# Attention scores in two row halves of TensorE, with the values products spread between the groups

## What was changed

The bf16 parts are cut from nine products to six (48 rows), and the two passes are loaded to different halves of the rows: scores use rows 0 to 47, reversed scores rows 64 to 112 with the row of maxima. The products of the two passes are issued alternately, the waits of both passes in front. The mask product becomes two products of 64 rows. The values products of a unit are done during the next unit, one block of keys after each of groups 1, 3, 5 and 7; pt then has a buffer for each of two units. The turning of the sums (after group 9) and the division (after the last group) come a unit later.

```diff
-KR = 9 * DK
+KR = 6 * DK
+UP = 64
+MQ = 128
 ...
-                    for i in range(3):
-                        for m, rows in ((0, slice(3 * i, 3 * i + 3)), (1, slice(i, 9, 3))):
+                    for m, i, rows in ((0, 0, slice(0, 4, 3)), (0, 0, slice(5, 6)), (0, 1, slice(1, 5, 3)), (0, 2, slice(2, 3)),
+                                       (1, 0, slice(0, 3)), (1, 1, slice(3, 5)), (1, 2, slice(5, 6))):
 ...
-        q = k.sb("q", [KR + 1, 4, HG, L], BF16)
-        key = k.sb("key", [KR + 1, 4, HG, L], BF16)
+        q = k.sb("q", [UP + KR + 1, 4, HG, L], BF16)
+        key = k.sb("key", [UP + KR + 1, 4, HG, L], BF16)
-        pt = k.sb("pt", [P, 2, HG, L])
+        pt = k.sb("pt", [P, 2, HG, ROW])
 ...
                 for m, dst in ((0, q), (1, key)):
-                    sp.dma_start(dst[0:KR, hg, :, :], d["qk9"][m, bass.ds(i, 1), :, :, hg * HG:(hg + 1) * HG].rearrange("a c k h t -> (a c k) h t")).then_inc(ld[hg], 16)
+                    for lo in (0, UP):
+                        src = d["qk6"][m, bass.ds(i, 1), :, :, hg * HG:(hg + 1) * HG].rearrange("a c k h t -> (a c k) h t")
+                        sp.dma_start(dst[lo:lo + KR, hg, :, :], src).then_inc(ld[hg], 16)
 ...
-                for j in range(hn):
-                    h, lo = h0 + j, j * w
-                    nc.tensor.matmul(psA[:, bank, lo:lo + w], q[0:KR, slot, h, qt * P:(qt + 1) * P], key[0:KR, slot, h, 0:w], start=True, stop=False)
-                    ins = nc.tensor.matmul(psA[:, bank, lo + w - P:lo + w], eye[:, :], mask[:, 0, :], start=False, stop=True)
-                ins.then_inc(scored, 1)
+                for at in range(0, P, MQ):
+                    if masked:
+                        ins = mask_rows(psA, 0, bank, at, lo + w - P)
+                    else:
+                        ins = nc.tensor.matmul(psA[at:at + MQ, bank, lo:lo + w], q[0:KR, slot, h0 + j, qt * P + at:qt * P + at + MQ],
+                                               key[0:KR, slot, h0 + j, 0:w], start=True, stop=False, skip_group_check=True)
 ...
+            def mask_rows(ps, row, bank, at, lo):
+                for half in range(at // 64, (at + MQ) // 64):
+                    ins = nc.tensor.matmul(ps[at:at + MQ, bank, lo:lo + P], eye[row:row + 64, half if MQ == P else 0, 0:MQ],
+                                           mask[row:row + 64, half, :], start=False, stop=True, skip_group_check=True)
+                return ins
+
+            def both(n, slot, g, ahead):
+                if ahead:
+                    room(n + 2, (slot + 2) % 4, g)
+                reversed_room(n, slot, g)
+                for j in range(GROUPS[g][2]):
+                    for masked in range(2):
+                        if ahead:
+                            up = scores(n + 2, (slot + 2) % 4, g, j, masked)
+                        down = reversed_scores(n, slot, g, j, masked)
+                if ahead:
+                    up.then_inc(scored, 1)
+                down.then_inc(rev_scored, 1)
 ...
-                    if ahead:
-                        scores(n + 2, (hg + 2) % 4, g)
-                    reversed_scores(n, hg, g)
-                    if g == 2 and not (first and hg == 0) and not (last and hg == 3):
+                    both(n, hg, g, ahead)
+                    if g in VALUES and not (first and hg == 0):
+                        sum_v(n - 1, (hg + 3) % 4, VALUES.index(g))
+                    if g == TURN_TOP and not (first and hg == 0) and not (last and hg == 3):
                         turn_top(n + 1, (hg + 1) % 2)
-                    if g == 4 and not (first and hg == 0):
-                        turn_o(n - 1, (hg + 1) % 2)
-                    if g == 5:
-                        sum_v(n, hg, 0)
-                    if g == 9:
-                        sum_v(n, hg, 1)
-                sum_v(n, hg, 2)
-                sum_v(n, hg, 3)
+                    if g == TURN_O and not (first and hg < 2):
+                        turn_o(n - 2, hg % 2)
```

More of the change, by code:

```diff
@@ L1322, in _ @@
                     sp.wait_ge(low, b * 2 + 2)
-                    for i in range(3):
-                        for m, rows in ((0, slice(3 * i, 3 * i + 3)), (1, slice(i, 9, 3))):
-                            src = parts[:, r, m, i, :].unsqueeze(1).to_broadcast([P, 3, L])
-                            sp.dma_start(d["qk9"][m, bass.ds(b, 1), rows].rearrange("a c k h t -> (a k h) c t"), src).then_inc(out[r], 16)
-                    sp.wait_ge(out[r], (n + 1) * 96)
+                    for m, i, rows in ((0, 0, slice(0, 4, 3)), (0, 0, slice(5, 6)), (0, 1, slice(1, 5, 3)), (0, 2, slice(2, 3)),
+                                       (1, 0, slice(0, 3)), (1, 1, slice(3, 5)), (1, 2, slice(5, 6))):
+                        dst = d["qk6"][m, bass.ds(b, 1), rows].rearrange("a c k h t -> (a k h) c t")
+                        src = parts[:, r, m, i, :].unsqueeze(1).to_broadcast([P, dst.shape[1], L])
+                        sp.dma_start(dst, src).then_inc(out[r], 16)
+                    sp.wait_ge(out[r], (n + 1) * 112)
                     sp.sem_inc(slot_free, 1)
@@ L1507 @@
 NG = len(GROUPS)
-ENDS = [4, 8, 10, 11]
+ROWS = [0, 512, 896, 1152, 1280]
+ROW = ROWS[-1]
 HB = B // 2
+VALUES, TURN_TOP, TURN_O = (1, 3, 5, 7), 3, 9
 def phase_attention(nc, d, s):
@@ L1517, in phase_attention @@
         k = Scope(nc, ctx, "a")
-        q = k.sb("q", [KR + 1, 4, HG, L], BF16)
-        key = k.sb("key", [KR + 1, 4, HG, L], BF16)
+        q = k.sb("q", [UP + KR + 1, 4, HG, L], BF16)
+        key = k.sb("key", [UP + KR + 1, 4, HG, L], BF16)
         mask_f, mask = k.sb("mask_f", [P, 2, P]), k.sb("mask", [P, 2, P], BF16)
-        eye = k.sb("eye", [P, P], BF16)
+        eye_f, eye = k.sb("eye_f", [P, 2, P]), k.sb("eye", [P, 2, P], BF16)
         minus = k.sb("minus", [4 * HG, L], BF16)
@@ L1536, in phase_attention @@
         (loaded, dv, consts, minus_ready, minus_in, ld0, ld1, ld2, ld3, mr0, mr1, mr2, mr3, scored, maxed, top_turned, top_ready, rev_scored, raised, v_ready, summed,
-         o_copied, o_turned, o_ready, wiped, sent0, sent1, brought, passed) = k.sems(
+         o_copied, o_turned, o_ready, wiped, sent0, sent1, brought, passed, pe_passed) = k.sems(
             "loaded dv consts minus_ready minus_in ld0 ld1 ld2 ld3 mr0 mr1 mr2 mr3 scored maxed top_turned top_ready rev_scored raised v_ready summed "
-            "o_copied o_turned o_ready wiped sent0 sent1 brought passed")
+            "o_copied o_turned o_ready wiped sent0 sent1 brought passed pe_passed")
         sent = (sent0, sent1)
@@ L1557, in _ @@
             sp.dma_start(mask_f[:, :, :], d["mask"]).then_inc(loaded, 16)
+            sp.dma_start(eye_f[:, :, :], d["eye_h"]).then_inc(loaded, 16)
             def load(i, hg):
                 for m, dst in ((0, q), (1, key)):
-                    sp.dma_start(dst[0:KR, hg, :, :], d["qk9"][m, bass.ds(i, 1), :, :, hg * HG:(hg + 1) * HG].rearrange("a c k h t -> (a c k) h t")).then_inc(ld[hg], 16)
+                    for lo in (0, UP):
+                        src = d["qk6"][m, bass.ds(i, 1), :, :, hg * HG:(hg + 1) * HG].rearrange("a c k h t -> (a c k) h t")
+                        sp.dma_start(dst[lo:lo + KR, hg, :, :], src).then_inc(ld[hg], 16)
             def row(n, hg):
                 sp.wait_ge(top_ready, n + 1)
-                sp.dma_start(q[KR:KR + 1, hg, :, :], top_row[:, (hg % 2), :]).then_inc(row_in[hg], 16)
+                sp.dma_start(q[UP + KR:UP + KR + 1, hg, :, :], top_row[:, (hg % 2), :]).then_inc(row_in[hg], 16)
             def unit(i, hg, first, last):
@@ L1580, in _ @@
             sp.wait_ge(minus_ready, 1)
-            sp.dma_start(key[KR:KR + 1, :, :, :], minus[:, :]).then_inc(minus_in, 16)
+            sp.dma_start(key[UP + KR:UP + KR + 1, :, :, :], minus[:, :]).then_inc(minus_in, 16)
             for n in range(2):
@@ L1593, in _, with room @@
             pe.wait_ge(consts, 1)
-            def scores(n, slot, g):
-                qt, h0, hn, w = max_groups(g)
-                bank = (slot * NG + g) % 2
+            def room(n, slot, g):
                 if at_least(n * NG + g, 2):
                     pe.wait_ge(maxed, n * NG + g - 1)
-                for j in range(hn):
-                    h, lo = h0 + j, j * w
-                    nc.tensor.matmul(psA[:, bank, lo:lo + w], q[0:KR, slot, h, qt * P:(qt + 1) * P], key[0:KR, slot, h, 0:w], start=True, stop=False)
-                    ins = nc.tensor.matmul(psA[:, bank, lo + w - P:lo + w], eye[:, :], mask[:, 0, :], start=False, stop=True)
-                ins.then_inc(scored, 1)
@@ L1608, in reversed_scores, with reversed_room, scores @@
-            def reversed_scores(n, slot, g):
+                    pe.sem_inc(pe_passed, 1)
+            def reversed_room(n, slot, g):
+                if at_least(n * NG + g, 2):
+                    pe.wait_ge(raised, n * NG + g - 1)
+                    pe.sem_inc(pe_passed, 1)
+            def scores(n, slot, g, j, masked):
+                qt, h0, hn, w = max_groups(g)
```

(88 more changed lines are left out.)

## The computation

```python
Q = _apply_rope(proj(W_q), positions, sin, cos)      # (8, 16, 512, 8)
K = _apply_rope(proj(W_k), positions, sin, cos)
V = proj(W_v)
scores = jnp.einsum('bhnd,bhmd->bhnm', Q, K) / jnp.sqrt(jnp.float32(D_K))
causal = jnp.tril(jnp.ones((S, S), dtype=bool))
scores = jnp.where(causal[None, None], scores, -jnp.inf)
attn = jax.nn.softmax(scores, axis=-1)
head = jnp.einsum('bhnm,bhmd->bhnd', attn, V)
```

## Baseline

| what | value |
|---|---|
| median of three runs | 2179.5 us |
| profiled execution, its own time | 2175.55 us |
| its span in the trace | 2174.0 us |
| mean granted clock of TensorE | 0.816 |
| TensorE busy | 1349.5 us (62%) |
| VectorE busy | 1267.7 us (58%) |
| ScalarE busy | 778.3 us (36%) |
| GpSimd busy | 974.3 us (45%) |
| maxima from psA, line 1698, VectorE | 216.9 us, 352 instructions |
| exponentials from psB, line 1754, ScalarE | 188.9 us, 352 instructions |
| first product of psA to last product of psO | 1429.2 to 1792.8 us |

### Profiler output for the unedited kernel

The page is one execution under the profiler, slowest core; times in us unless marked ns, Lnnn a source line. Parts: engine busy times, 40 slices in busy tenths (PEclk is TensorE's granted clock), DMA queues, the critical chain, the costliest instruction groups (busy, mean ns, idle before and its releaser), DMA issues. The chain is left out here.

```text
span 2174.0 us, 68860 instructions
## 1 busy us (share of the span) xinstructions
PE 1349.5 (62%) x24586; PEld 983.2 (45%) x24586; DVE 1267.7 (58%) x2588; ACT 778.3 (36%) x1142; POOL 974.3 (45%) x1226
## 2 busy tenths in 40 slices
PE   4500015799999999999534334069999996774000
PEld 2200014588878888888423222025555545664000
DVE  5585525466666666666598588866666642221333
ACT  3553412344444444444311212015555552332000
POOL 4367844455545545555133123024444433443776
PEclk9755558999999999999855676559999998997555
DMA  2054446555556555555532143122222215996222
GB/s 58 21 173 124 121 121 200 96 95 99 99 95 103 99 92 104 97 97 101 141 109 91 45 152 121 54 70 82 80 80 79 79 42 153 303 315 200 62 66 62
DMA packets 243162, 238.03 MB, mean 109 GB/s; under 512 B 27887, under 2 KB 214701, under 8 KB 243113
## 3 DMA queue, kind: packets, MB, share of 16 engines
q1 hardware_dynamic: 207481, 171.39, 32.2%
q0 software_dynamic: 21808, 53.48, 9.7%
q10 hardware_dynamic: 13824, 12.59, 1.9%
HBM read 140.48 MB, written 99.91 MB: 111 GB/s over the span
## 5 line engine op out<-in xcount | busy, mean ns | idle before, releaser
L838 DVE TENSOR_TENSOR c_aq<-c_q,c_a 128x256 f32<-128x256 f32 x1024 | 432.3, 425 | 242.7 <-PE c_q L776 215.4
L776 PE MATMUL c_q<-c_aq,c_rot 64*64 64x128 f32 x8192 | 423.1, 271 | 3.3 <-issue 3.3
L852 ACT ACTIVATE c_a<-c_args,c_half_ln 128x1024 f32<-128x1024 f32 x258 | 287.4, 1114 | 364.9 <-PE c_args L728 364.9
L789 PE MATMUL c_ys<-c_aq,c_cy 64*64 64x256 f32 x4096 | 314.5, 377 | 0.9 <-issue 0.9
L1698 DVE TENSOR_REDUCE a_top<-a_psA 128x1 f32<-128x512 f32 (+3 forms) x352 | 216.9, 640 | 110.3 <-PE a_psA L1605 105.8
L1754 ACT ACTIVATE a_pt<-a_psB 128x512 f32<-128x512 f32 (+1 forms) x352 | 188.9, 562 | 236.1 <-PE a_psB L1619 235.4
L764 PE MATMUL c_q<-s_mv,s_st 64*64 64x128 bf16 x4104 | 257.7, 222 | 6.0 <-issue 1.2
L776 PEld LDWEIGHTS c_q<-c_aq,c_rot 64*64 64x64 f32 x8192 | 228.1, 134 | 36.3 <-issue 2.5
L721 PE MATMUL c_args<-s_alog,c_sel 64*64 64x512 bf16 x1032 | 209.3, 383 | 8.4 <-DMA s_marg<-lnp 5.4
L728 PE MATMUL c_args<-s_marg,c_sel 56*64 56x256 bf16 x2064 | 205.8, 275 | 0.0
L764 PEld LDWEIGHTS c_q<-s_mv,s_st 64*64 64x64 bf16 x4104 | 150.9, 105 | 73.6 <-issue 27.6
(11 more groups left out here) (307 smaller groups left out, 2839.5 us busy)
## 6 DMA issues: line engine op xcount, KB each, us to landing
qk<-q_parts SPq DMA_DIRECT2D x48, 384.0 KB, 3.9
hdp<-t_hparts SPq DMA_DIRECT2D x96, 128.0 KB
s_st<-st SPq DMA_DIRECT2D x128, 96.0 KB
s_mv<-hdp SPq DMA_DIRECT2D x128, 96.0 KB
s_mv<-hdp SPq DMA_DIRECT2D x256, 48.0 KB
rows<-s_zeros SPq DMA_DIRECT2D x32, 384.0 KB
x_x<-rows POOLq DMA_DIRECT2D x48, 256.0 KB, 5.7
x_w<-keys_values ACTq DMA_DIRECT2D x96, 128.0 KB, 3.7
```

What stands on the lines that cost most here:

```text
L776: ins = nc.tensor.matmul(q[64 * y:64 * y + 64, half, x, 0:P], rot[64 * x:64 * x + 64, slot, v, :], aq[64 * x:64 * x + 64, j % 4, y, cols], ...
L789: ins = nc.tensor.matmul(ys[64 * y:64 * y + 64, x, 0:DI], cy[64 * x:64 * x + 64, slot, y, 64 * v:64 * v + 64], aq[64 * x:64 * x + 64, j % ...
L838: nc.vector.tensor_tensor(aq[:, j % 4, :, cols], q[:, half, :, 0:P], a[:, j % RING_A, :, cols], ALU.mult).then_inc(aq_ready, 1)
L852: ins = nc.scalar.activation(a[:, at:at + 2, :, :].rearrange("p u y e -> p u (y e)"), args[:, :, :], ACT.Tanh, bias=half_ln2[:, 0:1], scal ...
```

## Timing with the edit

Faster: a run takes 1.2% less time than it did.

The changed kernel took 2149.25 us (median of four runs, 2142.56 to 2154.5) against 2176.22 us for the kernel before (four runs, 2168.04 to 2180.79). The ratio is 0.988, with a 95% interval of 0.983 to 0.993: 27 us faster, where 72 us had been predicted, and outside the predicted range of 2085 to 2148 us by one microsecond.

A forecast was written before the change was run, and what follows sets the result against it. TensorE was taken to bound the attention loop, VectorE next. A unit of 7.6 us plus 0.7 of waits, 8.3, saves 77 us over 32 units; 2179.5 - 77 + 5 gives 2107.5, taken as 2108 us, range 2085 to 2148.

The forecast's parts named there:

- The overlap: Attention's score passes: the two row halves run at once, so a unit streams its columns in 4.0 us, not 6.3.
- TensorE's own time of 7.6 us: Attention unit after the change: scores 4.0 us, values products 2.7, turns and changes of tile shape 0.9; VectorE needs 7.3.
- The values products and turns: Attention unit on TensorE: values products stay at 2.7 us by columns; turns and changes of tile shape add an estimated 0.9.
- the scores' 4.0: Both score passes of a unit: 5120 + 4096 columns streamed once, 4.0 us on TensorE.
- The wait: With only two score banks, VectorE still starves behind a unit's first values block (1.07 us): 0.7 us added per unit.
- both ends of attention: About 5 us against the gain: first two units have one pass, twice the mask columns at half clock; also more loads.
- The two ways to slower: Attention scores: halves do not overlap, about 2230 us; or six weight loads a head hold them back, near 2140 us.

## Looking back

### Why the prediction was right in direction and wrong in size

Attention works in 32 units of four heads, each in 11 groups of score products, and TensorE set their length before the change: 10.8 us. The prediction put the changed unit at 8.3 us, from 7.6 us of TensorE's own work and 0.7 us of waits; it measured 9.71 us, and the kernel became 27 us faster instead of 72.

**The overlap: right.** The prediction said that the two row halves run at the same time, so that a unit streams 9216 columns once, 4.0 us, instead of 14336 one after another, 6.3 us. In the trace a group of 512 columns with all its masks occupies 0.36 us where one pass alone took 0.28 before. With both passes put on one row half and all else alike, the scores took 15.90 us a unit at half clock, which is every column one after the other. That run took 2534 us; even with its unit halved to full clock (11.1 us, an estimate) it would be slower than before the change.

**TensorE's own time of 7.6 us: 0.5 us too small.** With the marks (explained below) taken away and a third bank for the first pass, a unit takes 8.68 us: scores 5.17, values products 2.71, turns of maxima and sums 0.80. Adding up, over 24 units of that run, the shortest distance seen between neighbouring groups at each place of the unit gives 8.1 us, of which the scores are 4.6; this is an estimate of what TensorE needs when it never waits, and the other 0.6 us are waits. The values products and turns were foreseen at 2.7 and, with the changes of tile shape, 0.9. So the scores' 4.0 was the short term. Most of the gap is the changes of tile shape, for which the 0.9 left only 0.1 beside the turns: the last group before a values block or a turn takes about 0.11 us more than its columns, five times a unit. Each values block takes about 0.15 us more too, but that was within the 2.7. The Trainium skill's page "TensorEngine Tiling (Array Packing)", Key Properties, says that a change of tiling mode drains the engine; these extra times fit that, though the drain itself isn't seen.

**The wait: this is the step that failed.** The prediction added 0.7 us a unit, without a working, for VectorE starving behind the first values block. The measured unit is 1.6 us above the 8.1, and the wait stands elsewhere: from the first group of a unit to the second TensorE takes 1.06 us, where 0.36 would do, while behind the first values block under 0.2 us is lost. The largest part of the error is a cost that the prediction did not see at all. The change makes both waits of a group instructions of their own, each with an increment of a semaphore behind it (a mark), where before a wait stood on a weight load. In the trace the two lie 0.15 us apart in TensorE's sequencer, and a weight load follows the end of a late maximum by 0.27 us instead of 0.05. **With only the marks removed the unit fell from 9.71 to 9.01 us and the time from 2149 to 2124 us** (ratio to the kernel before 0.977, interval 0.975 to 0.980); with the waits put back on the weight loads as well, to 8.98 us and 2120 us. That is the main cause of the shortfall: some 25 of the missing 45 us. TensorE's own time is some 16 us more (0.5 us in 32 units, an estimate).

The marks cost that much because of the two banks: a group is now so short that the way from TensorE to VectorE and back decides. With two banks, group g+2 can start only when the maximum of g has been taken, while VectorE has 0.69 us of work left in g+1. Handover 0.27, the group 0.36 and about 0.2 us until VectorE starts make 0.8 us, more than 0.69; with a handover of 0.05 they make 0.6, and the circle closes in time. This sum is argued from the rows; what bears it out is that a third bank alone, with the marks left in, won just as much (8.97 us a unit, 2119 us, one run), and both together only 1.03 us (8.68 us, 2109 us) rather than the 1.47 of their sum. So marks and too few banks are one wait, and either cure takes most of it. Maxima cut to 128 columns, with marks and two banks, gave 8.89 us (one run): VectorE's slowness was in the wait too. Both runs that keep the marks stay 0.2 to 0.3 us above the one without, so the marks cost a little even where an early maximum or a third bank hides the wait.

**The rest.** About 6 us are given back at both ends of attention (5 had been foreseen). The values products, done a unit later, no longer wait for ScalarE, which was 0.7 us a unit before; the prediction had no term for it, and no run moved them alone, so what they are worth of the gain stays open. The two ways to slower did not occur: the halves overlap, and the weight loads, six a head instead of four, do not hold them back: the 768 columns of a group's half are 0.32 us at full clock, and the group takes 0.36.

That the kernel without marks and with a third bank took 2108.7 us, the very time predicted, is partly chance: it was 65 us faster than the kernel before (2173.7 us in those runs, where the prediction started from 2179.5), with a unit of 8.68 and not 8.3 us. Its 0.6 us of waits are near the 0.7 foreseen, but they stand ahead of the first values block and not behind it.

### What to carry to other kernels

When an engine's pieces of work get shorter, the handover between engines becomes a term of the sum: list how each wait is carried, on the instruction that needs it or as an instruction of its own in front, and compare the whole way round (handover, work, start of the other engine) with the time that the other engine can bridge from its buffers. A removed increment and a third buffer may cure the same wait, so try each alone before both. And look into the trace whether an experiment did what it was to do: undoing an order in the program does not undo it on an engine that picks its own.

### What the runs showed of the hardware

- A product of one row half can start before products of the other half that stand ahead of it in the program: 0.20 us before the masks, in the run with pairs undone. The Trainium skill's page "TensorE: Matmul & The Clock Gate", section "The mechanism", says that products start strictly in program order; here the measurement differs, and it decides.
- TensorE busy 86 of 86 us, with its scores on rows 64 to 127 only, was granted 0.50 of its clock (1.2 GHz) from before attention until its end, some 700 us (one run); the same products spread on both halves, at 78 of 86 us, were granted 1.00. What in the work of one half keeps the clock down wasn't tried.
- A wait with an increment behind it took 0.15 us of TensorE's sequencer, 0.05 us of it in the instruction itself; two in a row lengthened the handover from VectorE from 0.05 to 0.27 us.
